# Graph attention on one core: prologue and last super-tile reordered, the moving operand made in units of four column tiles with the bit tests behind it

## The diff under test

- `x` arrives in seven transfers of 2, 2, 4, 4, 4, 8 and 8 tiles where it was five of 4, 4, 8, 8 and 8. The last two groups share one deviation and shift. POOL normalises groups 4 and 5 alone. ACT rectifies groups 2 and 3 ahead of reading `h` of groups 1 and 2. PE multiplies group 3 behind the turned factors and group 4 behind the turned minimum.
- The sum of `ysum` and its broadcast move from DVE to ACT.
- From column tile 4 on, `gs` is made in units of four tiles: ACT scales four tiles to fp32 in `acc`, rounds all four in one copy of 128x516, and DVE subtracts once for all four. The unit of tiles 4 to 7 stands on DVE ahead of the weights of tile 4 and of the split of the factors (`cqp`) that PE turns behind the early products.
- On ACT the units of tiles 4 to 11 stand ahead of the first bit test, a further unit behind every second test. The copy of the first super-tile's sums moves ahead of its last two tests.
- In the last super-tile the last six column tiles, not four, are multiplied two banks at a time. For the last two banks one DVE reduction of both halves replaces ACT's copy and DVE's add; the maximum with `x - 1` on DVE replaces POOL's addition; the second store is split in two.

```diff
@@ -36,9 +36,9 @@
     G = T // GT
-    CHUNK = (1, 1, 2, 2, 2)
+    CHUNK = (2, 2, 4, 4, 4, 8, 8)
     C = len(CHUNK)
-    UNITS = ((0, 1), (1, 2), (2, 4), (4, 6), (6, 7), (7, 8))
+    UNITS = ((0, 1), (1, 2), (2, 4), (4, 6), (6, 8))
     ST = 8
@@ -63,13 +63,13 @@
     GB0 = 4
-    LOW_AT = 3
+    LOW_AT = 4
     LAST = 4
     LAST0 = 1
+    LAST_END = 6
     WARM = 30
     WARM_TURN = (6, 14, 10)
-    AHEAD = 8
     COPY_AT, ELU_AT, ADD_AT, OUT_AT = 1, (9, 11, 13, 15), (2, 1, 2, 2), 20
@@ -241,7 +244,7 @@
         gen_out = sem("gen_out")
-        DVE_TILES = [1, 1, 1, 1, 1, 1, 1, 3]
+        DVE_TILES = [1, 1, 1, 1, 0, 0, 1, 3]
         RUN_GROUPS = 3
@@ -266,7 +269,7 @@
             for c in range(C):
-                b = slice(at * GT, (at + CHUNK[c]) * GT)
+                b = slice(at, at + CHUNK[c])
                 sp.dma_start(xs[:, b, :], x_v[:, b, :]).then_inc(x_in[c], 16)
@@ -276,14 +279,14 @@
                 sp.dma_start(ring[:, n % R, :], adjT[n]).then_inc(adj_in[n % R], 16)
-            for half in range(2):
-
-                sp.wait_ge(last_res, 2 * half + 2)
-                t = (S - 1) * ST + half * HB
-                sp.dma_start(out_v[:, t:t + HB, :], res[:, half * HB:(half + 1) * HB, :]).then_inc(last_out, 16)
+            for a, b in ((0, HB), (HB, HB + QB), (HB + QB, ST)):
+
+                sp.wait_ge(last_res, b // QB)
+                t = (S - 1) * ST
+                sp.dma_start(out_v[:, t + a:t + b, :], res[:, a:b, :]).then_inc(last_out, 16)
             general = chosen(sp)
-            sp.wait_ge(last_out, 32)
+            sp.wait_ge(last_out, 48)
             with sp.If(general == 1):
@@ -332,16 +335,10 @@
                 pool.wait_ge(out_done, s * 16 + 16)
-            pool.wait_ge(xm_ready, 1)
-            for k in range(4):
-
-                b = slice(k * QB, (k + 1) * QB)
-                pool.wait_ge(last_relu, k + 1)
-                nc.gpsimd.tensor_tensor(res[:, b, :], res[:, b, :], xm[:, b, :], ALU.add).then_inc(relu_x, 1)
             general = chosen(pool)
             with pool.If(general == 1):
-                pool.wait_ge(last_out, 32)
+                pool.wait_ge(last_out, 48)
                 with pool.Fori(0, T) as t:
@@ -354,7 +351,7 @@
                 pe.wait_ge(xn_pool, g + 1)
-                pe.wait_ge(xn_dve, g + 1)
+                pe.wait_ge(xn_dve, len([k for k in range(g + 1) if DVE_TILES[k]]))
                 if g >= 2:
@@ -390,6 +387,16 @@
                     turn(g + 1)
+                if g == 3:
+
+                    pe.wait_ge(cq_ready, 1)
+                    c_wide(0)
+                    c_wide(1)
+                if g == LOW_AT:
+
+                    pe.wait_ge(low_ready, 1)
+                    pe.wait_ge(c_dve, 1)
+                    nc.tensor.transpose(ps[:, 7, 0:P], low[:, :].to_broadcast([P, P]), ident[:, :]).then_inc(low_turned, 1)
                 pe.wait_ge(yT_ready, g + 1)
@@ -401,22 +408,11 @@
                     keep_warm(WARM_TURN[2])
-                if g == 2:
-
-                    pe.wait_ge(cq_ready, 1)
-                    c_wide(0)
-                    c_wide(1)
-                if g == LOW_AT:
-
-                    pe.wait_ge(low_ready, 1)
-                    pe.wait_ge(c_dve, 1)
-                    nc.tensor.transpose(ps[:, 7, 0:P], low[:, :].to_broadcast([P, P]),
-                                        ident[:, :]).then_inc(low_turned, 1)
             def products(s, first, jb, banks, ends=False):
                     if first:
-                        pe.wait_ge(g_lo, jb + 1)
+                        pe.wait_ge(g_lo, jb + 1 if jb < GT else GT + jb // GT)
                     if first and jb == TINY_BLOCK:
@@ -440,10 +436,10 @@
                     last.then_inc(w_used, 1)
-            def quarters(s, first):
+            def quarters(s, first, n):
                 for quarter in range(4):
-                    for jb in range(T - (LAST0 if first else LAST), T):
+                    for jb in range(T - n, T):
                         products(s, first, jb, range(quarter * QB, (quarter + 1) * QB), quarter == 3)
@@ -467,16 +463,22 @@
                         products(0, True, jb + k, range(half * HB, (half + 1) * HB), half == 1)
-            quarters(0, True)
-            with pe.Fori(1, S) as s:
-                for jb in range(0, T - LAST, GB):
+            quarters(0, True, LAST0)
+
+            def super_tile(s, n):
+
+                for jb in range(0, T - n, GB):
                     for half in range(2):
                             products(s, False, jb + k, range(half * HB, (half + 1) * HB), half == 1)
-                quarters(s, False)
+                quarters(s, False, n)
+
+            with pe.Fori(1, S - 1) as s:
+                super_tile(s, LAST)
+            super_tile(S - 1, LAST_END)
             pe.wait_ge(viol_ready, 1)
@@ -545,6 +547,21 @@
                 nc.scalar.activation(gs[:, t, 0:D], hs[:, t, H0:HW], ACT.Copy, scale=vf[:, t:t + 1]).then_inc(g_hi, 1)
+
+            def g_unit(u):
+
+                act.wait_ge(v_ready, 1 if u < RUN_GROUPS else 2)
+                if u == 1:
+                    act.wait_ge(acc_free, 1)
+                if u >= 3:
+                    act.wait_ge(g_lo, GT + u - 2)
+                b = slice(u % 2 * GT, u % 2 * GT + GT)
+                for k in range(GT):
+                    t = u * GT + k
+                    last = nc.scalar.activation(acc[:, b.start + k, :], hs[:, t, H0:HW], ACT.Copy, scale=vf[:, t:t + 1])
+                last.then_inc(g_full, 1)
+                act.wait_ge(g_full, u)
+                nc.scalar.copy(gs[:, u * GT:(u + 1) * GT, 0:D], acc[:, b, :]).then_inc(g_hi, 1)
             def test_bits(s, pair, first):
@@ -564,14 +581,13 @@
             deviations(3)
+            rectify(2)
             read_h(1)
             factors(slice(0, ST))
-            rectify(2)
+            rectify(3)
             deviations(4)
-            rectify(3)
             read_h(2)
-            deviations(5)
             rectify(4)
@@ -591,20 +607,23 @@
             g_high(3)
+
+            act.wait_ge(yT_ready, G)
+            nc.scalar.activation(ysum_in[:, :], ysum[:, 0:G], ACT.Identity, accum_out=ysum[:, G:G + 1]).then_inc(ysum_sum, 1)
             read_h(7)
+            act.wait_ge(ysum_sum, 1)
+            nc.scalar.copy(square[:, :], ysum[:, G:G + 1].to_broadcast([P, P])).then_inc(ysum_ready, 1)
             act.wait_ge(h_act, G)
                                  scale=-1.0).then_inc(v_ready, 1)
-            g_high(4)
-            g_high(5)
+            g_unit(1)
             act.wait_ge(mean_mm, 1)
             nc.scalar.copy(c_rows, ps[0:T - ST, 5, 0:P]).then_inc(rows_ready, 1)
-            for t in range(GB0 + 2, AHEAD):
-                g_high(t)
+            g_unit(2)
             def copy_high(s):
@@ -634,20 +653,27 @@
                     last.then_inc(relu_ready, 1)
-            def rounds(s, first):
+            for pair in range(T // 2 - 2):
+                test_bits(0, pair, True)
+                if pair % 2 == 1 and pair // 2 + 3 < G:
+                    g_unit(pair // 2 + 3)
+            act.wait_ge(g_lo, GT + G - 1)
+            copy_high(0)
+            for pair in range(T // 2 - 2, T // 2):
+                test_bits(0, pair, True)
+
+            def rounds(s, copies):
                 for jb in range(T):
                     if jb % 2 == 1:
-                        test_bits(s, jb // 2, first)
-                    if first and jb + AHEAD < T:
-                        g_high(jb + AHEAD)
-                    if jb == COPY_AT and not first:
+                        test_bits(s, jb // 2, False)
+                    if jb == COPY_AT and copies:
                         copy_high(s - 1)
-                    if not first and jb in ELU_AT:
+                    if jb in ELU_AT:
                         elu_part(s - 1, ELU_AT.index(jb))
-            rounds(0, True)
-            with act.Fori(1, S) as s:
-                rounds(s, False)
+            rounds(1, False)
+            with act.Fori(2, S) as s:
+                rounds(s, True)
             act.wait_ge(w_in, 32)
@@ -694,10 +720,10 @@
             def moments(g):
-                if g in first_of:
-
-                    dve.wait_ge(x_in[first_of.index(g)], 16)
                 for t in range(g * GT, (g + 1) * GT):
+                    if t in first_of:
+
+                        dve.wait_ge(x_in[first_of.index(t)], 16)
                     nc.vector.bn_stats(bst[:, t, :], xs[:, t, :]).then_inc(stats_step, 1)
@@ -716,6 +742,8 @@
             def normalise(g):
+                if not DVE_TILES[g]:
+                    return
                 dve.wait_ge(rstd_ready, unit_of(g) + 1)
@@ -759,14 +787,12 @@
             normalise(4)
+            moments(7)
             aggregate(4)
+            normalise(5)
             split(1, slice(0, ST))
-            moments(7)
             shifts(4)
-            normalise(5)
-            aggregate(5)
             normalise(6)
-            shifts(5)
```

(40 more changed lines are left out.)

## The program it belongs to

```python
h = jnp.maximum(_layernorm(x), 0.0)
h = h @ W
s1, s2 = h @ a[:128, 0], h @ a[128:, 0]
e = leaky_relu(s1[:, None] + s2[None, :], 0.2)
attention = softmax(where(adj > 0, e, -9e15), axis=1)
out = x + elu(attention @ h)
```

## Baseline

| | before |
|---|---|
| median of 3 runs | 208.42 us |
| profiled execution, time / span | 208.61 / 206.9 us |
| PE, DVE, ACT, POOL busy | 195.0, 191.8, 169.5, 18.7 us |
| L434 + L437, the products (1024 of each) | 40% + 21% of the chain that ended last |
| L808 DVE weights, mean of one | 1275 ns |
| L547 ACT high half of `gs`, 32 of 128x129, mean | 392 ns |
| L815 DVE low half of `gs`, 32 of 128x129, mean | 344 ns |
| L616 ACT copy of 128x516 / L848 DVE add of 128x516, mean | 590 / 689 ns |
| L557 ACT bit test of two blocks, 64, mean | 1899 ns |
| DMA, mean over the span | 362 GB/s, about 418 in full slices |

### Profiler output for the unedited kernel

How to read it: one execution, slowest core, us unless ns; L and a number is a source line. 1 busy time by engine, 2 the same in 40 slices (tenths; PEclk the granted TensorE clock), 3 DMA queues, 4 the chain that set the end, 5 groups by cost and what they waited for, 6 DMA issues and landing times.

```text
span 206.9 us, 5892 instructions
## 1 busy us (share of the span) xinstructions
PE 195.0 (94%) x2251; PEld 179.0 (86%) x2251; DVE 191.8 (93%) x301; ACT 169.5 (82%) x273; POOL 18.7 (9%) x42
## 2 busy tenths in 40 slices
PE   6879899999999799999999999999999999999990
PEld 6769789999889699999999899999998999999980
DVE  1889999999999999999999799999996999999974
ACT  2367979999999889999565899999465999996652
POOL 1585012000000000001000000010000000010033
PEclk9999999999999999999999999999999999999997
DMA  6999977999999999999999999999999999997002
GB/s 149 370 418 418 419 291 253 389 392 399 415 420 412 420 416 422 416 418 416 329 401 419 417 420 420 420 420 373 360 418 419 420 421 420 420 418 195 1 0 103
DMA packets 20642, 74.83 MB, mean 362 GB/s; under 512 B 2436, under 2 KB 2704, under 8 KB 20368
## 3 DMA queue, kind: packets, MB, share of 16 engines
q1 hardware_dynamic: 19440, 69.74, 83.8%
q0 software_dynamic: 752, 4.73, 7.8%
q10 hardware_dynamic: 432, 0.13, 0.3%
HBM read 72.48 MB, written 3.68 MB: 368 GB/s over the span
## 4 chain that ended last, share of the span: by engine, by line
PE 66%; DVE 12%; DMA 9%; ACT 6%; issue 3%; POOL 2%; SPq 0%; DVEq 0%; POOLq 0%
PE ps L434 40%; PE ps L437 21%; DMA ring<-in_adjT 6%; DVE w L808 6%; PE ps L399 3%; ACT junk L557 3%; DMA xs<-in_x 3%; DVE gs L815 2%; POOL w L317 1%; ACT gs L547 1%; PE ps L362 1%; DVE acc L848 1%; ACT w L530 1%; PE ps L436 1%; DVE res L898 1%
## 5 line engine op out<-in xcount | busy, mean ns | idle before, releaser
L434 PE MATMUL ps<-gs,w 128*128 128x258 f16 x1024 | 173.7, 273 | 1.6 <-DVE acc L848 1.1
L437 PE MATMUL ps<-gs,w 128*128 128x129 f16 x1024 | 172.9, 220 | 0.0
L808 DVE SCALAR_TENSOR_TENSOR w<-cp,cqp,ring 128x1024 f32<-128x1024 f32 (+1 forms) x124 | 151.5, 1275 | 0.7 <-PE ps L437 0.5
L557 ACT ACTIVATE junk<-ring 128x2048 bf16<-128x2048 int32 x64 | 121.5, 1899 | 11.3 <-issue 10.0
L434 PEld LDWEIGHTS ps<-gs,w 128*128 128x128 f16 x1024 | 99.9, 98 | 15.7 <-DVE w L808 1.3
L437 PEld LDWEIGHTS ps<-gs,w 128*128 128x128 f16 x1024 | 100.0, 98 | 0.5
L332 POOL DMA_DIRECT2D out<-en x3 | 2.6, 879 | 147.4 <-DVEq L866 147.4
L557 ACT ACTIVATION_READ_ACCUMULATOR junk<-ring (+1 forms) x64 | 12.0, 187 | 0.0
L701 DVE BATCH_NORM_STATS2 bst<-xs 128x6 f32<-128x128 f32 x32 | 6.9, 277 | 4.7 <-DMA xs<-in_x 4.7
L547 ACT ACTIVATE gs<-hs,vf 128x129 f16<-128x129 f32 x32 | 11.2, 392 | 0.0
L815 DVE SCALAR_TENSOR_TENSOR gs<-hs,vf,gs 128x129 f16<-128x129 f32 x32 | 10.9, 344 | 0.0
(11 more groups left out here) (81 smaller groups left out, 73.3 us busy)
## 6 DMA issues: line engine op xcount, KB each, us to landing
ring<-in_adjT SPq DMA_DIRECT2D x128, 512.0 KB, 14.8
xs<-in_x SPq DMA_DIRECT2D x3, 512.0 KB, 6.4
cp<-c_scratch POOLq DMA_DIRECT2D x1, 1536.0 KB, 9.4
out<-in_x POOLq DMA_DIRECT2D x1, 1536.0 KB, 14.5
out<-en POOLq DMA_DIRECT2D x3, 512.0 KB, 8.5
xs<-in_x SPq DMA_DIRECT2D x2, 256.0 KB, 3.8
out<-res SPq DMA_DIRECT2D x2, 256.0 KB, 2.0
wT_sb<-in_wT ACTq DMA_DIRECT2D x1, 64.0 KB, 4.5
```

The source lines that it names most:

```text
L434: nc.tensor.matmul(ps[:, i, 0:2 * D], hi, gs[:, jb, :], start=(jb == 0), stop=False)
L437: last = nc.tensor.matmul(ps[:, i, 0:D], lo, gs[:, jb, 0:D], start=False, stop=(jb == T - 1))
L557: nc.scalar.activation(junk[:, pair % 2, :, :], ring[:, k:k + 2, :], ACT.Square, bias=-0.5, accum_out=bits[:, bass.ds(s * (T // 2) + pair, ...
L808: nc.vector.scalar_tensor_tensor(w[:, jb % WR, :], cp[:, bass.ds(s * SC, SC)], cqp[:, jb, 1:2], ring[:, jb % R, :], ALU.max, ALU.mult).the ...
```

## Timing with the edit

The edit cost 2.8% of the run time.

The changed kernel takes 214.44 us (median of 6 runs, 213.44 to 215.01) where the kernel before takes 208.48 us (median of 6 runs, 208.12 to 208.75): a ratio of 1.0283 (95% interval 1.0259 to 1.0308), 6.0 us slower. The profiled execution took 214.47 us with a span of 212.6 us.

What follows compares the result with a forecast made beforehand. PE was taken to bound the four super-tiles; -1.2 + 3.3 - 1.1 = +1.0 us in the first and -0.8 us in the tail made +0.2 us: 208.6 us, 8 times in 10 between 206.6 and 210.4.

Steps and rivals of the forecast that it cites:

- The wait behind the unit of four tiles: First super-tile: DVE idles for ACT's unit, the split ends near 29.9 us, PE waits about 3 us; +3.3 us.
- the new prologue order: Prologue: with the new order and smaller first transfers, products start 1.2 us earlier, near 24.0 us.
- the way to slower: First bit test and ring refill 3 us later, idle PE loses clock, tile 31's weights wait: 210.5 us; slower overall 0.42.
- The next super-tile: Restart after the first super-tile, at 71.15 us before: -1.2 + 3.3 - 1.1 = +1.0 us.
- The tail: Last step: POOL's 0.83 us and an ACT copy of 0.38 leave, a 0.35 maximum and longer reduction enter; -0.8 us.
- DVE's old pace of 1.46 us a tile: First super-tile: it held PE back by about 1 us in all; ACT's new pace is 1.44 beside PE's 1.34.

## Afterwards

### Why the prediction was wrong

**The main cause.** The change allocates a buffer of 32 bytes ahead of the ring into which all of the adjacency is loaded, and the ring's start moves from byte 91648 of a partition to 91680. The transfers fall from 420 to 410 GB/s. With that buffer allocated last, and nothing else altered, the changed kernel takes 211.56 us and not 214.44: 2.9 of the 6.0 us. The kernel before with 32 unused bytes in the same place also falls from 420 to 410 GB/s. The prediction read the diff as instructions and order alone; its sum has no term for where a buffer lies.

**Why so little a loss of rate cost so much.** In the kernel before, the 32 bytes cost 0.55 us (ratio 1.0023). Its last bit test began 2.8 us later, but ACT had waited 2.09 us for PE ahead of its first copy of the tail, and this slack took most of it up: the copy began 0.6 us later. The change had used the slack up. Its first bit test begins at 32.39 us and not at 29.51, so the ring's refill starts later, and its last one begins at 195.34 us even with the ring back at 91648, against 192.04 before. At 91680 it begins at 198.15, the copy follows at once, and the 2.8 us reach the end whole. Added up for the profiled executions: the last bit test is 6.1 us late (2.8 by the rate and 3.3 without it), 2.2 of that are taken up ahead of the first copy, which is 3.9 late, and the tail behind the copy is 1.8 longer. That is the 5.7 us between the spans, 212.6 and 206.9. What makes up the 3.3 is shown in part: with DVE's subtraction for the first unit of four tiles put behind the split of the factors, and nothing else altered, the last bit test began 1.3 us earlier.

**The wait behind the unit of four tiles: mechanism right, start and clock mis-sized.** The prediction said that DVE would stand idle for ACT's first unit of four tiles, and that PE's wait for the split of the factors behind it would cost 3.3 us. The split ended at 30.0 us, as forecast (29.9), but PE had worked until 27.6 and not until 26.7; DVE waited 1.86 us and PE 2.43. Against that, the new prologue order was credited with 1.2 us and brought 0.63 (the first product starts at 24.52 us, 25.15 before). The wait also took PE's clock from 2.4 to 1.2 GHz from about 30.9 to 34.2 us, 3.3 us at half the pace, by an estimate from that stretch a cost of 1.6 us; the sum had nothing for it, and only the way to slower named it. The next super-tile was forecast to start 1.0 us later; its first product starts at 73.38 us and not at 71.15, 2.2 us later. With the unit placed behind the split the first super-tile's sums were added at 69.43 us and not at 72.55, and the kernel took 212.81 us, 1.6 less.

By the Trainium skill, "TensorE: Matmul & The Clock Gate", "What's actually happening", TensorE's clock is gated down when the engine has been idle, and comes back with sustained work. The trace agrees: 2.43 us without a product, then a clock of 0.50. The same wait of 2.43 us in the changed kernel with the old order of the last products left it at 1.00, so the fall is no certainty; there the first sums were added 0.87 us earlier and the time was still 214.30 us.

**The tail: the step with the wrong sign.** The prediction took 0.8 us off, from POOL's addition (0.83 us) and one ACT copy (0.38) that leave the last step, and a maximum (0.35) that enters it. The longer reduction had no figure of its own; it takes 0.69 us where the addition takes 0.42, which leaves 0.6. Measured, the last step went from 3.10 us (ACT's copy at 201.30 to DVE's last result) to 2.67 (from the reduction at 207.29), 0.4 less. But it priced the last step alone. The new tail gives DVE POOL's work in all four steps, and its steps grow from 1.39 us to between 1.66 and 1.98 us (adds at 201.68, 203.34, 205.31, then the reduction at 207.29). They stand nearly end to end from ACT's first copy on, and that copy stands behind the last bit test and the making of `x - 1`. From this first copy to the end the new tail takes 11.3 to 11.6 us in the five kernels that have it, the old one 9.5 to 9.6 in the other three. In the changed kernel with the old order of the last products PE's last product starts 2.4 us earlier and the time does not change: the end hangs on DVE's steps, and these on the last block and ACT's test of it.

**What the parts add up to.** At the full rate, putting the unit behind the split and the old tail back takes 211.56 us to 207.81. Of the 3.2 us between their spans (209.8 and 206.6), 2.2 are there when the sums of the third super-tile's second four banks are added (160.38 and 158.16), and 1.0 comes behind that, in the last super-tile and the tail. Within this 1.0 the new tail takes 1.7 us more from ACT's first copy on, but the copy comes 0.7 us sooner after those sums. This division is read from two traces; no run had the new tail, the full rate and the unit moved together, and none changed the tail's steps alone. By it the new end of the kernel cost 1 us where 0.8 was credited. At the low rate, where the last block is later, it passes that lateness on to the end.

**The way to slower in the prediction** had the first bit test 3 us later (measured 2.9), the lost clock and late blocks, with 210.5 us. That is what happened, but with blocks later by the lost rate too, and with a longer tail, for neither of which it had a price; the range ended at 210.4. At the full rate the changed kernel still took 211.56 us, outside it.

**What was right.** DVE's old pace of 1.46 us a tile did hold PE back in the first super-tile, and with units PE has no hole from 36 us to the end of it. The prediction put that at about 1 us, and the trace bears the size out: from 36 us to the end of the first super-tile PE started 5.77 wide products a us before and 5.93 after, by a rough estimate worth 0.9 us over that stretch. The row of 68 to 71 us that it read for this is another thing, the pause between two super-tiles, which both kernels have (69.81 to 71.15 us before, 72.26 to 73.38 after). The units, the prologue's order and the tests behind them are no loss once the first unit and the ring's address are mended: with the old tail 207.81 us, ratio 0.9971, though the interval (0.9935 to 1.0007) leaves open whether that is a gain.

### What to carry to other kernels

Compare the addresses of the buffers that large transfers write to before and after any change that allocates something, and give new small buffers a place behind them; a full slice's GB/s in the profile shows a loss at once. When several engines are near their limit, ask who follows what: here the time between the last block's landing and the end was set by ACT's last test and DVE's steps, and moving POOL's work onto DVE made DVE's four steps longer by more than it took from the last one. A unit that makes several tiles at once belongs behind what the next engine needs first.

### What the runs showed of the hardware

Blocks of 512 KB (4 KB a partition) loaded without a break moved at 416 to 422 GB/s into a ring that starts at byte 91648 of each partition, and at 404 to 411 GB/s at 91680 and at 91712 (stretches of 10 us, five in each of the eight kernels: three kernels at the first byte, five at the others). 91648 is a multiple of 256 and of 512; 91680 (32 more) and 91712 (64 more) are multiples of 32 and 64 only. Whether 128, 256 or 512 is what counts, and whether other buffers that moved along play a part, was not tried.

The Trainium skill, "DMA: Bandwidth & Descriptors", "How a descriptor splits into AXI transactions", says that a descriptor which does not start at a multiple of 256 bytes is cut at the multiples, and that the bytes ahead of its start are fetched unused and still cost beats. It tells this of bytes fetched; here the destination moved and the source did not. The direction agrees with all eight kernels. An estimate by that page's beats of 32 bytes, for pieces of 4 KB 129 for 128 at 32 bytes off and 130 at 64 off, would be 0.8% and 1.6%; measured were 2.4% and 2.6% (410 and 409 GB/s for 420 in the window from 120 to 130 us). The measurement decides.

TensorE's clock fell to 0.50 after a wait of 2.43 us in two kernels (the changed one, and the same with the ring at 91648) and stayed full after the same wait in a third (the changed one with the old order of the last products). A row of shorter holes did it too. In the kernel with the ring at 91712 PE was busy 0.25 to 0.51 of each microsecond from 193 to 196 us, and the clock was 0.67, 0.50, 0.50 and 0.62 in the four behind them; with the unit alone moved PE was busy 0.24 to 0.72 of each from 193 to 197, and the clock was 0.53, 0.50 and 0.50 in the next three. In the changed kernel itself PE was busy 0.22 to 0.59 of each from 196 to 199 us, and the clock stayed at 1.00.
